# A Mamba-2 block with a sparse feed-forward: load order, the step between halves, the norm chain and the last unit's output banks

**Profiler page.** How to read it: one execution, slowest core, us unless ns; L and a number is a source line. 1 busy time by engine, 2 the same in 40 slices (tenths; PEclk the granted TensorE clock), 3 DMA queues, 4 the chain that set the end, 5 groups by cost and what they waited for, 6 DMA issues and landing times.

```text
span 1982.0 us, 28851 instructions
## 1 busy us (share of the span) xinstructions
PE 1896.8 (96%) x10416; PEld 1482.4 (75%) x10416; DVE 1446.2 (73%) x1698; ACT 1164.6 (59%) x1903; POOL 953.6 (48%) x692
## 2 busy tenths in 40 slices
PE   6998999999999999999997999999999999999986
PEld 4776767777777777777775777878787878777865
DVE  4876646867687777867674878787778787777766
ACT  2434346666777676767674666656566656565642
POOL 6566643545555454555453443444444444444432
PEclk9999999999999999999998999999999999999999
DMA  2324463455453636363645335242525252424240
GB/s 86 112 79 145 135 213 91 121 171 159 149 181 131 215 127 208 134 208 118 211 137 179 118 103 173 80 153 81 158 81 158 81 158 77 152 71 156 73 128 30
DMA packets 123100, 264.59 MB, mean 133 GB/s; under 512 B 18112, under 2 KB 24384, under 8 KB 122704
## 3 DMA queue, kind: packets, MB, share of 16 engines
q1 hardware_dynamic: 88784, 162.60, 25.9%
q10 hardware_dynamic: 34176, 100.16, 16.0%
HBM read 216.82 MB, written 45.88 MB: 133 GB/s over the span
## 4 chain that ended last, share of the span: by engine, by line
PE 71%; POOL 8%; issue 7%; DMA 7%; ACT 3%; DVE 3%; SPq 1%; ACTq 0%; POOLq 0%; DVEq 0%
PE bank L992 31%; PE bank L1047 4%; PE bank L1094 4%; PE bank L1099 4%; PE bank L1088 4%; PE bank L1012 4%; DMA wxs<-wp 4%; PE bank L1025 3%; PE bank L670 3%; PE bank L643 3%; POOL wxp L1330 3%; PE bank L1054 3%; PE bank L1037 2%; DMA wlo_scratch<-stage 2%; POOL stage L1365 1%
## 5 line engine op out<-in xcount | busy, mean ns | idle before, releaser
L992 PE MATMUL bank<-xnp,wxp 128*128 128x512 f32 x3432 | 870.8, 405 | 31.9 <-POOL wxp L1330 18.3
L992 PEld LDWEIGHTS bank<-xnp,wxp 128*128 128x128 f32 x3432 | 636.1, 189 | 192.7 <-POOL wxp L1330 35.0
L1330 POOL TENSOR_TENSOR wxp<-wxs,wxp 128x512 fp32r<-128x512 f32 x286 | 387.1, 1355 | 604.3 <-ACT wxp L1194 604.3
L1419 DVE SCALAR_TENSOR_TENSOR conv<-bank,cws,conv 128x509 f32<-128x509 f32 (+2 forms) x480 | 358.0, 746 | 11.3
L1201 ACT ACTIVATE conv<-bank,cbs,cws 128x512 f32<-128x512 f32 x160 | 124.1, 776 | 289.5 <-PE bank L992 271.1
L1360 POOL TENSOR_TENSOR yl<-gT,yh 128x1024 fp32r<-128x1024 f32 x64 | 155.3, 2427 | 210.4 <-ACT yh L1258 210.4
L1194 ACT ACTIVATE wxp<-wxs 128x512 fp32r<-128x512 f32 x286 | 178.4, 624 | 81.7 <-DMA wxs<-wp 81.5
L1506 DVE SCALAR_TENSOR_TENSOR M<-M,gb 128x1024 f32<-128x1024 f32 x128 | 184.4, 1441 | 7.5 <-DVE gb L1498 0.5
L1245 ACT ACTIVATE ya<-xT,dch 128x128 f32<-128x128 f32 x512 | 156.2, 391 | 0.0
L1094 PE MATMUL bank<-wosh,yh 128*128 128x512 f32 x512 | 136.6, 409 | 4.8 <-ACT yh L1258 4.8
L1047 PE MATMUL bank<-M,xdt 128*64 128x128 f32 x2048 | 128.2, 279 | 12.7 <-DVE acc L1527 12.7
(11 more groups left out here) (161 smaller groups left out, 2824.1 us busy)
## 6 DMA issues: line engine op xcount, KB each, us to landing
wxs<-wp SPq DMA_DIRECT2D x288, 256.0 KB, 3.6
wosh<-whi_scratch ACTq DMA_DIRECT2D x64, 512.0 KB, 6.5
wosl<-wlo_scratch ACTq DMA_DIRECT2D x64, 512.0 KB, 11.0
ecs<-ecs_scratch ACTq DMA_DIRECT2D x112, 256.0 KB, 4.8
stage<-wout SPq DMA_DIRECT2D x64, 256.0 KB, 3.2
whi_scratch<-stagh SPq DMA_DIRECT2D x64, 256.0 KB, 2.0
wlo_scratch<-stage SPq DMA_DIRECT2D x64, 256.0 KB, 2.5
wxs<-w SPq DMA_DIRECT2D x56, 256.0 KB, 2.8
```

Of the source, the lines that this page charges most:

```text
L992: last = pe.matmul(bank(k), wxp[:, k % 2, a, kk, :], xnp[:, b, kk, :], start=kk == 0 and a + b == 0, stop=kk == KT - 1 and a == 1)
L1330: pool.tensor_tensor(wxp[:, k % 2, 1], wxs[:, k % AHEAD], wxp[:, k % 2, 0], ALU.subtract).then_inc(w_lo, 1)
L1419: last = dve.scalar_tensor_tensor(out=conv[:, n % CB, back:], in0=bank(k)[:, 0:TH - back], scalar=cws[:, g, j, i:i + 1], in1=conv[:, n % C ...
```

**Starting point.**

- median of 3 runs: 1989.05 us (1984.93 to 1992.81)
- the profiled execution: 1983.69 us, span 1982.0 us
- TensorE busy: 1896.8 us (96%)
- VectorE busy: 1446.2 us (73%)
- ScalarE busy: 1164.6 us (59%)
- GpSimd busy: 953.6 us (48%)
- DMA: 264.59 MB, mean 133 GB/s

**Computes.**

```python
xn = layernorm(x)                                  # x: 1 x 1024 x 512
out = x + mamba(xn) + ffn(xn)

def mamba(h):                                      # 128 heads of 64, 8 groups, state 128
    z, xBC, dt = split(h @ in_proj_w.T)            # 8192, 10240, 128 columns
    xBC = silu(conv4(xBC) + conv_b)                # causal, depthwise
    dt = softplus(dt + dt_bias)
    y = chunked_scan(xBC, dt, -exp(A_log)) + D * x
    y = y * silu(z)
    y = y * rsqrt(mean(y * y, by group) + EPS) * norm_w
    return y @ out_proj_w.T

def ffn(xf):
    inter = xf @ c1_w.T @ c2_w.T                   # rank 16, 1792 columns
    idx = argmax of each block of 32 columns       # 56 blocks
    h = relu(xf . w1[idx])
    return h @ w2t[idx]
```

**Patch.** There are four parts. SyncE issues the load of a weight tile two tiles further ahead than it did, relative to the staging of the output weights, and each cell's first slice is fetched at the end of the cell before. In the cell that projects the last tile of the first half, that tile is projected ahead of the output product, and the reload of `xnp` is issued half by SyncE and half by ScalarE; in the next cell, the diagonal product comes before the first projections. The norm's chain (statistics, square root, normalization, turning, rank product) is done by halves, the products for the step sizes come after the first `inward`, and the activation table is loaded early by a square root of a constant. In the last unit the output product goes to the two banks of projection in turn. In the last of the feed-forward steps, the weight's split comes before the hidden units' split.

```diff
         def sync(sp):
-            for t in range(NT):
+            for t in range(CH):
                 sp.dma_start(residual(t), hidden[t * P:(t + 1) * P, :]).then_inc(s_hid[t], 16)
             sp.dma_start(c1s[:], c1).then_inc(s_wc, 16)
             sp.dma_start(c2s[:], c2).then_inc(s_wc, 16)
-            for i in range(AHEAD):
+            sp.dma_start(wxs[:, 0], source(0)).then_inc(d_f[0], 16)
+            for t in range(CH, NT):
+                sp.dma_start(residual(t), hidden[t * P:(t + 1) * P, :]).then_inc(s_hid[t], 16)
+            for i in range(1, AHEAD):
                 sp.dma_start(wxs[:, i], source(i)).then_inc(d_f[i], 16)
...
# prologue, scalar
+            act.wait_ge(s_const, 4)
+            act.activation(warm[:], epsc[:], ACT.Sqrt)
+            spread(0)
+            for t in range(CH):
+                turned_x(t)
+            spread(1)
+            part_x(0)
+            ranks(0)
+            high(0)
+            for t in range(CH, NT):
+                turned_x(t)
+            part_x(1)
+            ranks(1)
+            high(1)
             copy_mask(0)
             for n in range(STEPS):
-                high_hidden(n)
-                high(item2(n))
+                if n < STEPS - 1:
+                    high_hidden(n)
+                    high(item2(n))
+                else:
+                    high(item2(n))
+                    high_hidden(n)
...
# prologue, vector
+            for t in range(CH):
+                measure(t)
+            invert(0)
+            normalize(0)
+            normalize(1)
+            measure(4)
+            measure(5)
+            normalize(2)
+            measure(6)
+            normalize(3)
+            measure(7)
+            invert(1)
+            for t in range(CH, NT):
+                normalize(t)
...
# prologue, tensor
+            for t in range(CH):
+                flip(t)
+            pe.wait_ge(s_wc, 32)
+            to_rank(0)
+            flip(4)
+            flip(5)
+            pe.wait_ge(s_const, 6)
+            pe.wait_ge(s_rc, 1)
+            gate(0)
+            flip(6)
+            flip(7)
+            to_rank(1)
             inward(0)
             gate(1)
+            pe.wait_ge(s_rc, 2)
             turn(0)
+            pe.wait_ge(s_wdt, 48)
+            steps_of(0)
             for n in range(STEPS):
                 if n + 2 < STEPS:
                     gate(n + 2)
                 if n + 1 < STEPS:
                     inward(n + 1)
+                    if n == 0:
+                        steps_of(1)
                     turn(n + 1)
...
# scan
+        def closes(q):
+            return G * TILES - 1 in tiles_of(q)
+        def opens(q):
+            return G * TILES in tiles_of(q)
+        def into(q):
+            if q // CH + 1 < UNITS:
+                return Y[:, 512:512 + HID]
+            return tb[:, q % 2 * TH:q % 2 * TH + HID]
...
# scan, sync
-                for kk in range(KT):
-                    if kk < KT - 1:
-                        sp.wait_ge(xn_free, kk + 1)
-                    else:
-                        sp.wait_ge(t_mm, done(G * TILES))
+                for kk in range(KT // 2):
+                    sp.wait_ge(xn_free, kk + 1)
                     sp.dma_start(xnp[:, :, kk].bitcast(F32), xn_dram[:, :, kk]).then_inc(d_xn[kk], 16)
...
-            for k in range(AHEAD + 2, TILES + AHEAD):
+            for k in range(AHEAD + 2, TILES + AHEAD + 2):
                 load_tile(k)
             for q in range(CELLS):
...
-                if two:
+                if q == 0:
                     fetch(two[0])
                 for i, k in enumerate(tiles_of(q)):
-                    load_tile(k + AHEAD)
+                    load_tile(k + 2 + AHEAD)
                     if two and i == 1:
                         keep(two[0])
                         fetch(two[1])
+                    if i == 3 and G * TILES - 1 in tiles_of(q):
+                        other_half()
                     if two and i == 3:
                         keep(two[1])
-                if G * TILES - 1 in tiles_of(q):
-                    other_half()
+                        if slices(q + 1):
+                            fetch(slices(q + 1)[0])
...
# scan, tensor
         def diagonal(q):
-                pe.wait_ge(acc_d, done(q))
+                if q // CH + 1 < UNITS or q % CH == 0:
+                    pe.wait_ge(acc_d, done(q))
+                else:
+                    pe.wait_ge(r_v, done(q))
...
         def project_out(q):
-                y_out = Y[:, 512:512 + HID]
+                y_out = into(q)
+                if q // CH + 1 == UNITS:
+                    if q % CH == 0:
+                        pe.wait_ge(conv_d, done(convs(UNITS * TILES)))
+                        pe.wait_ge(z_d, done(gates(UNITS * TILES)))
+                    pe.wait_ge(acc_d, done(q - 1))
...
+                if opens(q):
+                    diagonal(q)
+                    segment_a(q + 1)
                 for k in ks[0:2]:
                     project(k)
-                diagonal(q)
-                if more:
-                    segment_a(q + 1)
+                if not opens(q):
+                    diagonal(q)
+                    if more:
+                        segment_a(q + 1)
...
                 for k in ks[3:4]:
                     project(k)
+                if closes(q):
+                    for k in ks[4:]:
+                        project(k)
                 if more:
                     segment_b(q + 1)
                     gram(q + 1)
                 project_out(q)
                 square_sum(q)
-                for k in ks[4:]:
-                    project(k)
+                if not closes(q):
+                    for k in ks[4:]:
+                        project(k)
...
# scan, scalar
+            def other_half():
+                for kk in range(KT // 2, KT):
+                    if kk < KT - 1:
+                        act.wait_ge(xn_free, kk + 1)
+                    else:
+                        act.wait_ge(t_mm, done(G * TILES))
+                    act.dma_start(xnp[:, :, kk].bitcast(F32), xn_dram[:, :, kk]).then_inc(d_xn[kk], 16)
...
                 square(q)
+                if closes(q):
+                    leave_bank(ks[2])
                 if more:
                     exp_b(q + 1)
                 load_row(q + 2)
-                for k in ks[2:3]:
-                    leave_bank(k)
+                if not closes(q):
+                    for k in ks[2:3]:
+                        leave_bank(k)
                 for k in ks[1:2]:
                     silu(k)
                 for k in ks[3:4]:
                     leave_bank(k)
+                if closes(q):
+                    other_half()
+                    leave_bank(ks[4])
```

More of the change, by code:

```diff
@@ L173, in prologue @@
         rstd = sb(ctx, "rstd", [P, NT])
+        warm = sb(ctx, "warm", [P, 1])
         xn = sb(ctx, "xn", [P, 2, HID])
@@ L256, in source, with flipped @@
             return w1[n % FT] if i % 2 and i < 2 * STEPS - 1 else w2[n % FT]
+        def flipped(t):
+            if t < CH:
+                return banks[t % 2][:, 0:HID]
+            return banks[1][:, (t + 1) % 2 * HID:((t + 1) % 2 + 1) * HID]
         def halfbank(n):
@@ L347, in gpsimd @@
             pool.wait_ge(s_mask, 5)
-            low(0)
             pool.wait_ge(s_part, 1)
             pool.tensor_tensor(xnp[:, 1], xnz[:], xnp[:, 0], ALU.subtract).then_inc(s_split, 1)
+            low(0)
             low(1)
@@ L359, in gpsimd @@
             for n in range(STEPS):
-                low_hidden(n)
-                low(item2(n))
+                if n < STEPS - 1:
+                    low_hidden(n)
+                    low(item2(n))
+                else:
+                    low(item2(n))
+                    low_hidden(n)
                 if n + 2 < STEPS:
@@ L417, in scalar, with spread, turned_x, part_x @@
             act.sem_inc(w_hi, CREDIT)
[L418 to L427, removed]
+            def spread(half):
+                part = slice(half * CH, (half + 1) * CH)
+                act.wait_ge(s_bn, 2 * CH * (half + 1))
+                act.activation(rstd[:, part], mv[:, part, 1], ACT.Sqrt, bias=epsc[:, 0:1]).then_inc(s_std, 1)
+            def turned_x(t):
+                act.wait_ge(s_xt, t + 1)
+                act.activation(normed(t), flipped(t).rearrange("p (k c) -> p k c", k=KT), ACT.Copy).then_inc(s_xnT, 1)
+            def part_x(half):
                 act.wait_ge(s_xnT, CH * (half + 1))
-                if half == 0:
-                    high(0)
                 act.activation(split(half)[:, 0], (xn1 if half else xnz)[:], ACT.Copy).then_inc(s_part, 1)
-            high(1)
-            for half in range(2):
+            def ranks(half):
                 act.wait_ge(s_r, half + 1)
@@ L580, in steps_two, with measure @@
                     last.then_inc(s_tb, 1)
-            for t in range(NT):
+            def measure(t):
                 dve.wait_ge(s_hid[t], 16)
```

(31 more changed lines are left out.)

**Effect.** Faster: a run takes 2.2% less time than it did.

The changed kernel takes 1945.28 us (median of 4 runs, 1944.09 to 1946.02), beside 1989.92 us for the kernel before (4 runs, 1984.93 to 1992.81): 0.9778 of it, 95% interval 0.9757 to 0.9798, so 44.6 us less. The profiled execution took 1945.33 us, its span is 1943.6 us, 38.4 us shorter than the span before.

What follows compares the result with a forecast made beforehand. TensorE, busy nearly throughout, was taken to set the end, so only waits in front of it could be won: 13 + 7 + 5 + 5 = 30 us, 1989 to 1959 us, range 1944 to 1980.

Steps and rivals of the forecast that it cites:

- the reload of the input between the halves: Reload wait between the halves, 10.3 us: last tile runs ahead of the output product, whose work covers the transfer; 7 us won.
- 5 for the last unit: Last unit's 12.7 us wait for the accumulation: first wait stays, 5 of the other 9.2 us won; VectorE still finishes accumulation first.
- 5 for the start: Before the first transpose, 14.1 us: normalizing after four tiles brings it forward by about 5 us; moved products only change places.
- the loads' term: First half, split tiles late by 18.3 us in 28 waits: issuing loads two tiles earlier removes most, 13 us won.
- the first of the four waits: Last unit, first wait for the accumulation: its 3.46 us stays, since that cell still waits as before.
- The strongest way to the other side: 28 staging cells: loads wait for GpSimd, staging held back, ScalarE blocks; 62 us of waits, about 2016 us; slower 0.04.

**Why the prediction was right.**

The forecast was 1959 us, in the range 1944 to 1980. It held that the change could win only idle time in front of TensorE, and added up four waits: 13 us for weight loads that no longer queue behind the staging of the output weights, 7 for the reload of the input between the halves, 5 for the last unit, 5 for the start. Measured were 1945.28 us beside 1989.92. All four waits shrank and the direction was right, but the time lies 1.3 us above the lower bound. Two things made it so: the loads' term was too small, and the forecast put at nothing what a wait costs in TensorE's busy time. In the profiled executions, by the windows view (the scan has 64 cells; in the first 28 of them slices of output weights are fetched, scaled and stored, and the second stretch holds these but the last):

```
stretch                  forecast   gain   in idle   in busy   granted clock
                                           time      time      before, after
start to cell 0             5        6.3     1.9       4.4      0.97, 0.99
cell 0 to 27 (staging)     13       19.8    13.7       6.2      1.00, 1.00
cell 27 to 32 (reload)      7        5.8     3.2       2.6      0.95, 0.99
cell 32 to 60               0        0       0         0        1.00, 1.00
cell 60 to the end          5        6.5     4.1       2.3      0.92, 0.96
sum                        30       38.4    22.9      15.5
```

Idle time fell by 22.9 us, less than the 30 us that were forecast; 15.5 us came out of the busy time of the same 10,416 matmuls. Outside the staging cells that busy time, 9.3 us, goes with a higher granted clock. So three of the four terms were larger than the idle time that was won, and that their totals came near the forecast is in part luck. The rows of the staging cells and of the reload, before and after:

```profile
334.06:1050.36 716.30, 699.68 (x3868) 542.39 (x3868) 541.22 (x616) 488.93 (x797) 374.90 (x285) 1.00 0.50 160
327.74:1024.21 696.47, 693.51 (x3868) 542.65 (x3867) 543.31 (x616) 490.40 (x797) 368.41 (x285) 1.00 0.51 165
...
1050.36:1195.96 145.60, 134.85 (x726) 104.06 (x726) 95.74 (x108) 80.05 (x131) 59.41 (x44) 0.95 0.45 143
1024.21:1164.05 139.84, 132.26 (x726) 103.64 (x725) 96.46 (x108) 82.89 (x133) 59.21 (x44) 0.99 0.46 147
```

**The main cause is the order of SyncE's program.** In the kernel before, the loads of weight tiles queued behind the waits of the staging of the output weights, and with only the loads moved two tiles forward the kernel took 1963.14 us in place of 1988.21, a ratio of 0.9865, with 20.2 us less in the cells that stage. Putting only the loads back in the changed kernel cost 60 us, 48.8 us of it in these cells. That is more than the loads won, because the change also fetches each cell's first slice earlier, which was left in and by itself cost 31 us in the kernel before. The timeline of the kernel before, all engines, shows the queue (start, duration, engine; SPq and ACTq rows are issues):

```profile
782.79 0.35 SPq L912 DMA_DIRECT2D stage<-wout  x1
...
783.19 0.95 SPq L884 DMA_DIRECT2D wxs<-wp  x2
...
788.84 0.63 ACT L1194 ACTIVATE wxp<-wxs 128x512 fp32r<-128x512 f32 x1 [3.95 <-DMA wxs<-wp]
...
789.89 0.71 ACT L1186 ACTIVATE stage<-stage,nws 128x512 f32<-128x512 f32 x1
...
790.88 3.07 PE L992 MATMUL bank<-xnp,wxp 128*128 128x512 f32 x12 [0.58 <-POOL wxp L1330]
...
792.65 0.33 SPq L917 DMA_DIRECT2D whi_scratch<-stagh  x1
...
795.97 0.90 SPq L884 DMA_DIRECT2D wxs<-wp  x2
```

L992 is the projection, L884 a weight tile's load, L912 a slice's fetch, L917 its store. The load at 783.19 us went out only when the earlier slice had left and the next one's fetch had been issued. ScalarE stood 3.95 us for it, and only then scaled the next slice (789.89). SyncE stood until GpSimd had finished that slice (792.65), and issued the next loads at 795.97. The two engines held each other up: SyncE waited for the slice that ScalarE had not reached, because ScalarE waited for the tile that SyncE had not loaded. The waits over the staging cells before, ScalarE's for raw weight tiles and SyncE's for slices:

```profile
ACT wxp L1194 <- DMA wxs<-wp: 73.6, 29, 5.4
...
SPq L917 <- POOL stage L1365: 453.0, 54, 12.0
```

After the change, the loads are far enough ahead (all engines, the same place):

```profile
767.19 1.73 SPq L962 DMA_DIRECT2D wxs<-wp  x2
...
770.36 0.33 SPq L995 DMA_DIRECT2D whi_scratch<-stagh  x1
...
771.83 3.04 PE L1069 MATMUL bank<-xnp,wxp 128*128 128x512 f32 x12
```

SyncE still waits for the slices, 125.3 us in place of 453.0, but nothing urgent stands behind that. TensorE's matmuls waited 15.7 us for split tiles in these cells before and 0.9 us after.

**The term that was mis-sized: 13 us for the loads, read from TensorE's idle time.** They were worth 19.8 us. In the staging cells the idle time of TensorE's matmul records fell by 13.7 us (716.30 - 699.68 = 16.6 before, 696.47 - 693.51 = 3.0 after), which is the 13 us of the forecast; but the busy time of the same 3,868 matmuls fell by 6.2 us as well, and by 6.4 us with the loads alone moved. The rows of waits, matmuls and weight loads apart, in the staging cells of the kernel before:

```profile
PE bank L992 <- POOL wxp L1330: 15.7, 26, 2.0
```

```profile
PEld bank L992 <- POOL wxp L1330: 25.7, 26, 2.2
```

The weight loads stood 25.7 us for the split tiles, the matmuls 15.7; after the change 3.1 and 0.9. The gain of 19.8 us lies between the two falls, 22.6 and 14.8. A lower clock is not the reason for the 6.2 us: the granted clock is 1.00 in both, and the weight loads' busy time is the same (542.39 and 542.65 us). The likely reason, argued and not shown, is overlap. A tile's 12 matmuls take 3.07 us behind a wait, but two tiles that follow each other take less than twice that:

```profile
776.61 5.86 PE L992 MATMUL bank<-xnp,wxp 128*128 128x512 f32 x24
```

That is 0.28 us less than 2 x 3.07; lost at 26 stops it would be about 7 us, by this estimate. The Trainium skill says on the page "Perfetto Trace Analysis", section "Identifying the Most-Contended Engine", that matmul busy time is not a good measure of how close TensorE is to its peak, because pipelined instructions look smaller in the trace, and names the share of the peak that its matmul operations make up and the busy share of the weight loads in its place. This trace agrees as far as the weight loads go: their busy time stayed the same while that of the same matmuls fell by 6.2 us.

**The early fetch of each cell's first slice is no part of the gain.** The forecast gave it no price of its own. Alone it made the kernel 1.46% slower (1.0146); beside the loads that run ahead it changes nothing that shows (696.47 us in the staging cells with it, 696.05 without). It does no harm there, since nothing is late behind it.

**The reload, 7 us forecast, 5.8 us measured, with other reasons for part of it.** The forecast let the output product cover the transfer. The waits of 10.3 us for it did go to zero, but TensorE then waits 3.3 us for the split of the last tile, as the forecast feared, and 3.6 us for the accumulation, since the projections that stood in front of the diagonal product now stand behind it. So idle time fell by only 3.2 us, and the other 2.6 us are busy time at a granted clock of 0.99 in place of 0.95, which the forecast did not count. The diagonal product behind the second wait takes 3.53 us in place of 1.97. The timeline of the changed kernel:

```profile
1035.59 3.08 PE L1069 MATMUL bank<-xnp,wxp 128*128 128x512 f32 x12 [3.26 <-POOL wxp L1439]
...
1051.45 3.53 PE L1127 MATMUL bank<-M,xdt 128*64 128x128 f32 x32 [3.60 <-DVE acc L1636]
```

In the run with only the loads moved, which also issued the reload ahead of one of them, 2.1 us of the 5.8 were there already. Made alone, without the loads, the new step won 0.5 us, as a tile then came 4.39 us late.

**The last unit, 5 us forecast, 6.5 us measured.** As forecast, the first of the four waits stayed (3.45 us), and the other three gave less than their 9.2 us, since VectorE was not free earlier: new waits of 1.30 us stand in front of the output product of the next two cells, and the output product of the last cell waits 4.61 us in place of 3.67. Idle time fell by 4.1 us, close to the 5; the other 2.3 us are busy time at a granted clock of 0.96 in place of 0.92. The same stretch took 71.1 to 75.9 us in four kernels that leave it as it was, so the 6.5 us of one pair of executions is a rough figure.

**The start, 5 us forecast, 6.3 us measured.** The first transpose comes at 10.14 us in place of 14.11, and the first product of the feed-forward's second matrix 4.9 us earlier (47.34 and 52.25 us); the gain then stays near that up to the scan. But idle time fell by only 1.9 us: four waits of 12.3 us in all stand in front of the transposes in place of one of 14.1. The other 4.4 us are busy time, and they did not recur in full: the changed kernel with the loads put back has the same prologue and was 2.5 us faster up to the scan, with 2.4 us less idle time and the busy time of before (299.25 and 299.33 us).

**What the traces leave open.** The profiled spans differ by 38.4 us, the medians by 44.6 us. The profiled execution of before, at 1983.69 us, was 6.2 us faster than its median. Where its other runs lost that was not profiled. The granted clock differs between them: of ten further runs of the kernel before, the fastest (1985.10 us) shows 0.990 and the four slowest (1989.63 to 1996.15 us) 0.984 to 0.987; the four of the changed kernel show 0.994 to 0.997. The new norm chain, the last unit's banks and the order in the last feed-forward step were not tried alone, so what each is worth is read from stretches of single executions and not shown by an experiment.

The strongest way to the other side was a chain: loads that wait for GpSimd further on hold the staging back, ScalarE blocks on it in order, and TensorE stops. Its first two links came, in the staging cells after:

```profile
SPq L962 <- POOL wxp L1439: 295.5, 106, 7.6
...
ACT stage L1288 <- DMA stage<-wout: 22.9, 8, 4.6
```

SyncE waits 295.5 us for GpSimd's split tiles, 6.5 before, and ScalarE waits 22.9 us for raw slices, a wait that is not among its rows before. The last link did not come: TensorE's matmuls wait 0.9 us for split tiles there.

**What to carry to other kernels.**

Where one engine's program holds both urgent loads and a chain that waits for other engines, put the urgent loads ahead of those waits, before anything in the chain is moved forward: here two tiles were enough (no other number was tried), the order of the loads alone was worth 20 us, and an earlier fetch without it cost 31 us in the same cells. Read a stop of TensorE from the waits of its weight loads as well as from its matmuls' idle time, and expect more than the idle time: here 19.8 us where idle time fell by 13.7, and 15.5 of 38.4 us over the whole span came out of busy time. A part that takes away a wait is worth only what the next wait behind it leaves (10.3 us of waits gone, 3.2 us of idle time and 5.8 us in all won), so look for that next wait in the same stretch.

**What the runs showed of the hardware.**

In the four kernels that leave the last unit as it was, the stretch from cell 60 to the end took 71.1, 74.7, 75.9 and 72.1 us, with a granted clock of 0.92, 0.89, 0.84 and 0.90. In the two with its new banks it took 64.6 and 66.2 us at 0.96 and 0.92. The diagonal product behind a wait of 3.46 us took 1.97 us in one cell and 3.44 us in another of the same form, at granted clocks of 1.00 and 0.56, so part of such waits is followed by work at 1.2 GHz, the lower level of the clock, and not all of them in each execution. The rows of the kernel with the loads alone, last unit:

```profile
1889.10 3.44 PE L1047 MATMUL bank<-M,xdt 128*64 128x128 f32 x32 [3.46 <-DVE acc L1527]
...
1909.96 3.26 PE L1047 MATMUL bank<-M,xdt 128*64 128x128 f32 x32 [3.45 <-DVE acc L1527]
```

In the kernel before, the product behind the same wait took 2.62 us in the first of these cells, at 0.72, and 1.97 us in the second, at 1.00. The start of the program has a similar scatter: up to cell 0 the four kernels with the old norm chain took 334.1 to 337.9 us, the two with the new one 327.7 and 331.6. So a wait of some microseconds costs more than its idle time, by an amount that changes from run to run; that the four runs of the changed kernel lie within 1.9 us and the four of before within 7.9 us fits this, but was not tested.
